# Experts' rows turned by DMA transposes, with a transfer of their own for token and gate, and 39 tiles of work

## Chip, cores and metric

One core of a Trainium2 chip runs the kernel. The metric is the device time of one execution in microseconds. The times of before are 730.1, 730.46 and 734.1 us, median 730.46.

## What is computed

A transformer layer on x of 8 x 512 tokens by 256. Attention and the mixture of experts both read the same normalised rows, and both are added to x:

```python
xn = _layernorm(x, axis=-1)
x = x + _L0_attn_ref(xn, ...) + _L0_ffn_ref(xn, Wg, W1, W2)

# _L0_ffn_ref: T = 4096 tokens, E = 8 experts, F = 512
probs = softmax(xt @ Wg)
# each expert picks its T // E most probable tokens; tok2exp is one expert for each token
for e in range(E):
    gate = jnp.where(tok2exp == e, weights, 0.0)
    h = jax.nn.gelu(xt @ W1[e], approximate=False) @ W2[e]
    out = out + gate[:, None] * h
```

So each token goes to one expert, and its row is multiplied by that expert's W1 (256 x 512) and W2 (512 x 256).

## The kernel before, in words

Five engines run programs written out by hand, one function for each (`sync` is SP, `gpsimd` is POOL, `scalar` is ACT, `vector` is DVE, `tensor` is PE), and keep in step by semaphores alone. The order of work on an engine is the order of the code.

First come the projections of all eight batches, then eight rounds of attention with the routing worked in between. The routing gives each token a place in a list `sorted_rows` in device memory, sorted by expert, in which each expert's part is filled up to a whole number of tiles of 128 rows. POOL scatters each token's row there (`scatter`, L551): 256 high halves and 256 low halves in fp16, then the token's number and its gate, 1032 bytes in all. Rows that no token takes hold a token number beyond the last (`NO_TOKEN`), for which gather and scatter do nothing. The list has TILES = 40 tiles. With 4096 tokens and eight experts, at most 32 + 7 = 39 of them can hold tokens.

The expert stage works through the list a tile of 128 rows at a time, with eight slots (q = s modulo 8) for the rows of tile s:

- SP: `load_tile` (L432) loads a tile's rows, tokens and gates in one transfer to `xs_sb`. Its wait is for the scatter of the tile that had the slot (`ob_out[q]`). The first eight loads stand ahead of the last store of x + attention (`store_sum(B - 1)`).
- PE: `turn_x` (L1218) turns the four 128 x 128 blocks of a tile with four transposes into a PSUM bank, `up` (L1228) multiplies with W1 in 24 matmuls (three products of the high and low halves), and `down` (L1242) with W2 in 12. In the loop the order is `down` of tile s, `up` of tile s+2, `turn_x` of tile s+3. At each head of eight tiles `experts_of` (L1224) reads and unpacks the experts' numbers.
- DVE: `take_x` (L992) copies the turned rows to `xT`, `low` (L996) makes the low half of the gelu's result, and `combine` (L1000) multiplies by the gate and adds the gathered row of x + attention.
- ACT: `gelu` (L715) and its high half (L718).
- POOL: `tile_c` (L592) gathers the tile's rows of x + attention by token, `scatter_c` (L599) scatters the finished rows to the output. The gather of tile s+6 is issued ahead of the scatter of tile s. The gather waits for the tile's load (`xs_in[q]`), the scatter for `combine`.

In the trace's names `pr_all` is the memory in which the stage's tiles lie (`xs_sb`, `xT`, `hg`, `hh`, `xg`, `ob`), `xnp` holds W1, `vt` and `qs` hold W2, and `ps` is PSUM.

Of the kernel before, what the change touches and what calls it, by code (L numbers as in the profile page):

```python
# [5 lines left out]
F32, F16, BF16 = mybir.dt.float32, mybir.dt.float16, mybir.dt.bfloat16  # L6
# [15 lines left out]
AHEAD = 6  # L22
TILES = NT + X
HG = 4
NG = H // HG
# [61 lines left out]
def layer(nc, x, w_kqv, b_kqv, w_proj, b_proj, slopes, wg, w1, w2, out):  # L87
# [3 lines left out]
    ws_d = nc.dram_tensor("expert_parts", [X, P, 2, 2, 1024], F16, kind="Internal").ap()  # L91
    xs_d = nc.dram_tensor("sorted_rows", [TILES * P, ROW // 2], I32, kind="Internal").ap()
    out_rows = out.rearrange("b s e -> (b s) e")
    xa_t = xa_d.rearrange("(b t p) e -> b p t e", p=P, t=TB)

    with ExitStack() as ctx:
# [86 lines left out]
        def cut(n_bytes, dt, pattern=None, **dims):  # L183
# [64 lines left out]
        pos_made, scattered, list_init, w1_in, w2_in = sem("pos_made"), sem("scattered"), sem("list_init"), sem("w1_in"), sem("w2_in")  # L248
        xs_in, tt_made, xT_made, h_made, hg_made, hh_made, hl_made, o_made, ob_made = (
            sems("xs_in", SLOTS), sem("tt_made"), sem("xT_made"), sem("h_made"), sem("hg_made"), sem("hh_made"),  # L250
            sem("hl_made"), sem("o_made"), sem("ob_made"))
# [24 lines left out]
        def _(sp):  # L276
# [161 lines left out]
            store_sum(B - 1)  # L438
            with sp.Fori(1, TILES // SLOTS) as k:
                for q in range(SLOTS):  # L440
                    sp.wait_ge(ob_out[q], k * 16)
                    load_tile(k * SLOTS + q, k, q)
            for q in range(SLOTS):
                sp.wait_ge(ob_out[q], 16 * (TILES // SLOTS))


        @block.gpsimd
        def _(pool):
# [102 lines left out]
            def scatter(t):  # L551
                pool.indirect_dma_start(out=xs_d, out_offset=bass.IndirectOffsetOnAxis(ap=pos[:, t:t + 1].bitcast(U32), axis=0),  # L552
                                        in_=xnp[:, t, :].bitcast(I32), in_offset=None).then_inc(scattered, 16)

            pool.wait_ge(bias_made, 1)
            for q in range(NQ):
                expert_low(q)
            pool.dma_start(xs_d.rearrange("(s p) c -> p s c", p=P),
                           empty[:, :].bitcast(I32)[:, None, :].broadcast_to([P, TILES, ROW // 2])).then_inc(list_init, 16)
# [32 lines left out]
            def tile_c(s, k, q):  # L592
                token = xs_sb[:, q, 2 * E:2 * E + 2].bitcast(U32)
                wait_apart(pool, xs_in[q], 16 * (k + 1))
                pool.indirect_dma_start(out=xg[:, q, :], out_offset=None, in_=xa_d,  # L595
                                        in_offset=bass.IndirectOffsetOnAxis(ap=token, axis=0),
                                        bounds_check=T - 1, oob_is_err=False).then_inc(xg_in[q], 16)

            def scatter_c(s, k, q):  # L599
                token = xs_sb[:, q, 2 * E:2 * E + 2].bitcast(U32)  # L600
                wait_apart(pool, ob_made, s + 1)
                pool.indirect_dma_start(out=out_rows, out_offset=bass.IndirectOffsetOnAxis(ap=token, axis=0),  # L602
                                        in_=ob[:, q, :], in_offset=None,
                                        bounds_check=T - 1, oob_is_err=False).then_inc(ob_out[q], 16)
# [3 lines left out]
            for q in range(AHEAD):  # L608
                tile_c(q, 0, q)
            with pool.Fori(0, TILES // SLOTS - 1) as k:  # L610
# [4 lines left out]
            k = TILES // SLOTS - 1  # L615
            for q in range(SLOTS):
                s2 = q + AHEAD
                if s2 < SLOTS:
                    tile_c(k * SLOTS + s2, k, s2)
                scatter_c(k * SLOTS + q, k, q)  # L620
# [3 lines left out]
        def _(act):  # L624
# [96 lines left out]
            gelu(1, 1)  # L721
            with act.Fori(1, TILES // 2) as k:
                for q in range(2):
                    gelu(2 * k + q, q)


        @block.vector
        def _(dve):
# [271 lines left out]
            def combine(s, k, q):  # L1000
                dve.wait_ge(o_made, s + 1)
                dve.wait_ge(xg_in[q], k * 16 + 16)
                after(dve, ob_out[q], k * 16)
                dve.scalar_tensor_tensor(out=ob[:, q, :], in0=bank[4 + q % 2][:, 0:E],  # L1004
                                         scalar=xs_sb[:, q, 2 * E + 2:].bitcast(F32), in1=xg[:, q, :],
                                         op0=ALU.mult, op1=ALU.add).then_inc(ob_made, 1)

            def steps(s, k, tiles, more=SLOTS):
                for q in range(tiles):
                    combine(s + q, k, q)  # L1010
                    if q < more + 1:
                        low(s + q + 1, (q + 1) % 2)
                    if q < more - 1 or more == SLOTS:
                        take_x(s + q + 3, (q + 1) % 2)

            invert(NG * B - 2)
            take_x(0, 0)
            take_x(1, 1)
            invert(NG * B - 1)
# [5 lines left out]
            low(0, 0)  # L1025
            take_x(2, 0)
            steps(0, 0, SLOTS)
            with dve.Fori(1, TILES // SLOTS - 1) as k:
                steps(k * SLOTS, k, SLOTS)
            steps(TILES - SLOTS, TILES // SLOTS - 1, SLOTS, SLOTS - 2)  # L1030


        @block.tensor
        def _(pe):
# [182 lines left out]

            def turn_x(s, k, q):  # L1218
                pe.wait_ge(xs_in[q], k * 16 + 16)
                for j in range(4):  # L1220
                    last = pe.transpose(bank[q % 2].bitcast(F16)[:, j * P:(j + 1) * P], xs_sb[:, q, j * P:(j + 1) * P], id16[:, :])
                last.then_inc(tt_made, 1)

            def experts_of(k, count=SLOTS):  # L1224
                code = pe.value_load(codes[0:1, bass.ds(k, 1)], min_val=0, max_val=X ** SLOTS - 1)
                return [pe.snap((code // X ** j) % X, min_val=0, max_val=X - 1) for j in range(count)]

            def up(s, q, e):  # L1228
                pe.wait_ge(xT_made, s + 1)
                after(pe, hg_made, s - 1)  # L1230
                terms = [(0, 0), (0, 1), (1, 0)]
                for f in range(FC):
                    for k in range(EC):
                        for j, (a_, b_) in enumerate(terms):
                            c0 = k * FF + f * P
                            last = pe.matmul(bank[2 + q][:, f * P:(f + 1) * P],  # L1236
                                             w1_sb[:, bass.ds(e, 1), a_, c0:c0 + P].rearrange("p x w -> p (x w)"),
                                             xT[:, q, b_ * EC + k, :], start=(k == 0 and j == 0),
                                             stop=(k == EC - 1 and j == 2))
                last.then_inc(h_made, 1)  # L1240
# [15 lines left out]
            pe.wait_ge(exp_made, NSJ * NG * B)  # L1256
            turn_x(0, 0, 0)
            turn_x(1, 0, 1)
            pe.wait_ge(w1_in, 32)
            first = experts_of(0, 2)  # L1260
            up(0, 0, first[0])
            turn_x(2, 0, 2)
# [4 lines left out]
            up(1, 1, first[1])  # L1267
            pe.wait_ge(w2_in, 32)
            pe.wait_ge(y_copied, NG * B)

            def steps(s, k, more=SLOTS):
                experts = experts_of(k) + (experts_of(k + 1, 2) if more == SLOTS else [])
                for q in range(SLOTS):
# [3 lines left out]
                    if q < more - 1 or more == SLOTS:  # L1277
                        turn_x(s + q + 3, k + (q + 3) // SLOTS, (q + 3) % SLOTS)

            steps(0, 0)  # L1280
            with pe.Fori(1, TILES // SLOTS - 1) as k:
                steps(k * SLOTS, k)
            steps(TILES - SLOTS, TILES // SLOTS - 1, SLOTS - 2)


# [20 lines left out]
```

## Time and profile before

| | us |
|---|---|
| median of three runs | 730.46 |
| the profiled execution, its own time | 731.07 |
| its span, first to last instruction | 729.0 |
| mean granted TensorE clock | 0.945 of full speed |
| PE busy in the span | 573.8 |
| DVE | 431.7 |
| ACT | 332.8 |
| POOL | 331.3 |

The profile is of one execution. Its span ends 2.07 us short of its own time, which is 0.6 us above the median. Busy time of an engine over the span mixes stages with different limits, so each stage has to be read by itself: the expert stage is the last 180 us. The profile's clock is that which TensorE was granted, as a share of 2.4 GHz. Waits are inferred from semaphore events: a wait for several is put down to the one that came last. DMA-issuing instructions of SP are shown with the time in which they are issued; a transfer's time to landing runs from the start of its issue.

### The profile page before, as it was taken

The numbers are of one execution on the slowest core, as the hardware profiler recorded it, in microseconds if no ns is written. First come the engines' busy times: TensorE is split into PE (matmuls) and PEld (weight loads), VectorE is DVE, ScalarE is ACT, GpSimd is POOL, SyncE is SP. The second block draws the span as 40 slices with busy tenths as digits, with TensorE's granted clock in tenths as the row PEclk, the third lists the DMA queues.
The fourth block names the chain that finished last, engine by engine and source line by source line (L and its number), as shares of the span: only waits on it lengthen the run. The fifth ranks groups of instructions, "written<-read, shape, count | busy, mean of one in ns | idle before, by whom it ended". The sixth has DMA issues, their size and how long they took to land.

```text
span 729.0 us, 13950 instructions
## 1 busy us (share of the span) xinstructions
PE 573.8 (79%) x4711; PEld 350.5 (48%) x4712; DVE 431.7 (59%) x861; ACT 332.8 (46%) x625; POOL 331.3 (45%) x483
## 2 busy tenths in 40 slices
PE   1977586668879788788759798786887699898992
PEld 1544353334435345345325345343246587787882
DVE  4663447959995994995995775762122243343441
ACT  3463553146754645644634465655651232332330
POOL 5556111223542433433522375985632655565651
PEclk9999799879999989999989999998899899999997
DMA  4799685853322331421511342523673233333310
GB/s 130 205 226 172 227 286 190 246 159 90 106 83 73 118 95 54 142 70 54 161 51 42 114 140 86 182 99 109 220 285 111 84 99 87 99 99 112 98 54 1
DMA packets 79687, 92.14 MB, mean 126 GB/s; under 512 B 10562, under 2 KB 68867, under 8 KB 79623
## 3 DMA queue, kind: packets, MB, share of 16 engines
q1 hardware_dynamic: 69264, 69.82, 32.5%
q0 software_dynamic: 6672, 17.91, 7.8%
q10 hardware_dynamic: 3696, 3.67, 1.9%
q8 instruction: 35, 0.57, 0.4%
q14 instruction: 20, 0.16, 0.1%
HBM read 49.60 MB, written 40.18 MB: 123 GB/s over the span
## 4 chain that ended last, share of the span: by engine, by line
PE 48%; DVE 24%; POOL 9%; issue 7%; DMA 4%; ACT 4%; SPq 2%; POOLq 0%; DVEq 0%; ACTq 0%
DVE mx L821 10%; PE ps L1236 10%; PE ps L1137 8%; PE ps L1248 8%; PE ps L1041 6%; PE ps L1123 5%; PE ps L1112 4%; PE ps L1093 3%; POOL sorted_rows L552 3%; DVE mx L816 2%; POOL yn L549 2%; POOL pr_all L575 2%; ACT pr_all L633 2%; PE ps L1090 1%; ACT pr_all L705 1%
## 5 line engine op out<-in xcount | busy, mean ns | idle before, releaser
L705 ACT ACTIVATE pr_all<-ps 128x512 f32<-128x512 f32 x320 | 180.8, 597 | 194.8 <-PE ps L1112 193.2
L821 DVE TENSOR_REDUCE mx<-ps 128x2 f32<-128x768 f32 (+1 forms) x192 | 157.3, 858 | 35.1 <-PE ps L1093 34.1
L575 POOL TENSOR_SCALAR_AFFINE_SELECT pr_all<-pr_all 128x384 f32<-128x384 f32 x128 | 64.2, 526 | 172.9 <-ACT pr_all L705 172.8
L1112 PE MATMUL ps<-qs,ks 128*128 128x512 f16 (+2 forms) x448 | 115.0, 332 | 14.3 <-ACT pr_all L705 6.6
L1093 PE MATMUL ps<-ks,qs 128*128 128x384 f16 (+3 forms) x512 | 117.0, 314 | 0.0
L1090 PE MATMUL ps<-maxmask,idb 128*128 128x256 bf16 (+1 forms) x320 | 83.8, 262 | 24.6 <-DVE mx L821 20.5
L1123 PE MATMUL ps<-pr_all,vt 128*17 128x512 f32 (+3 forms) x1024 | 85.6, 454 | 10.9 <-POOL pr_all L578 10.9
L1236 PE MATMUL ps<-pr_all,xnp 128*128 128x128 f16 x960 | 82.7, 228 | 0.7 <-DVE pr_all L994 0.6
L1137 PE MATMUL ps<-wp,yn 128*128 128x256 f32 x256 | 70.1, 402 | 13.4 <-DVE xr L846 8.0
L1236 PEld LDWEIGHTS ps<-pr_all,xnp 128*128 x960 | 69.0, 100 | 13.9 <-issue 1.3
L715 ACT ACTIVATE pr_all<-ps 128x512 f32<-128x512 f32 x40 | 23.9, 597 | 110.7 <-PE ps L1236 110.7
L1248 PE MATMUL ps<-vt,pr_all 128*128 x320 | 61.7, 281 | 13.5 <-DVE pr_all L998 7.0
L1112 PEld LDWEIGHTS ps<-qs,ks 128*128 128x128 f16 x448 | 38.5, 100 | 68.7 <-ACT pr_all L705 35.3
L1137 PEld LDWEIGHTS ps<-wp,yn 128*128 128x128 f32 x256 | 46.3, 194 | 37.5 <-issue 18.9
L595 POOL DMA_INDIRECT pr_all<-x_plus_attention,pr_all x40 | 42.0, 1050 | 46.5 <-DMA pr_all<-sorted_rows 35.9
L1093 PEld LDWEIGHTS ps<-ks,qs 128*128 128x128 f16 x512 | 51.9, 101 | 19.3 <-issue 3.3
L1090 PEld LDWEIGHTS ps<-maxmask,idb 128*128 128x128 bf16 x320 | 32.0, 101 | 52.7 <-DVE mx L821 28.0
L549 POOL TENSOR_TENSOR yn<-ysb,rec_wide 128x512 f32<-128x512 f32 x32 | 40.7, 1270 | 33.4 <-PE ps L1137 28.8
L1004 DVE SCALAR_TENSOR_TENSOR pr_all<-ps,pr_all 128x256 f32<-128x256 f32 x40 | 19.4, 484 | 55.8 <-PE ps L1248 48.1
L840 DVE STREAM_TRANSPOSE rec_wide<-rec 128x512 f32<-128x512 f32 x32 | 22.8, 711 | 49.0 <-POOL yn L549 48.4
L602 POOL DMA_INDIRECT out_dram<-pr_all x40 | 42.1, 1054 | 19.1 <-issue 10.4
L795 DVE SCALAR_TENSOR_TENSOR pr_all<-ps,bqk,pr_all 128x512 f16<-128x512 f32 x32 | 23.6, 746 | 42.5 <-ACT pr_all L658 42.5
(178 smaller groups left out, 852.4 us busy)
## 6 DMA issues: line engine op xcount, KB each, us to landing
qs<-q_parts SPq DMA_DIRECT2D x64, 100.0 KB
ks<-k_parts SPq DMA_DIRECT2D x64, 96.0 KB
sorted_rows<-ecmp POOLq DMA_DIRECT2D x1, 5160.0 KB, 22.4
pr_all<-sorted_rows SPq DMA_DIRECT2D x40, 129.0 KB, 2.1
k_parts<-pr_all SPq DMA_DIRECT2D x16, 256.0 KB, 3.1
q_parts<-pr_all SPq DMA_DIRECT2D x16, 256.0 KB, 2.8
xr<-in_L_attn_x_dram SPq DMA_DIRECT2D x8, 512.0 KB, 4.3
w_h<-in_L_ffn_W_dram SPq DMA_DIRECT2D x16, 256.0 KB, 3.5
```

What stands on the lines that cost most here:

```text
L549: pool.tensor_tensor(yn[:, G % NG, :], ysb[:, G % 2, :], rec_wide[:, :], ALU.mult).then_inc(y_normal, 1)
L575: pool.affine_select(out=v, in_=v, compare_op=ALU.is_ge, fill=0.0, base=0, pattern=[[0, 3], [1, P]], channel_multiplier=-1).then_inc(sel_m ...
L705: act.activation(dst, src, ACT.Exp, scale=SCORE).then_inc(exp_made, 1)
L821: last = dve.tensor_reduce(mx[:, n1 % 2, :, 2 * g + c, t], ps[:, 2 * (u % 2):2 * (u % 2) + 2, c0:c0 + w], AX, ALU.max)
L1041: last = pe.matmul(out, lhs(a_, k), rhs(b_, k), start=(k == 0 and j == 0), stop=(k == EC - 1 and j == 2))
L1090: pe.matmul(diag, idb[:, :], maxmask[:, None, :].broadcast_to([P, len(ends), P]), start=True, stop=False, skip_group_check=True)
L1093: last = pe.matmul(dst[:, c0:c0 + w], qs[:, p1, e, 2 * g + i, P * t:P * (t + 1)], ks[:, p1, 2 * g + i, 0:w], start=False, stop=True, skip_ ...
L1112: last = pe.matmul(out, ks[:, p, c, t * P:(t + 1) * P], rhs, start=True, stop=True, skip_group_check=True)
L1123: last = pe.matmul(bank[6][32 * h:32 * h + VW, t * P:S], vt[:, n, t, g * HG + h, :], pr_all[:, HG * (g % 2) + h, W_AT[t]:W_AT[t] + S - t * ...
L1137: last = pe.matmul(dst, yn[:, g, t * P:(t + 1) * P], wp[:, g, :], start=(begin and g == 0), stop=(g == NG - 1), skip_group_check=True)
L1236: last = pe.matmul(bank[2 + q][:, f * P:(f + 1) * P], w1_sb[:, bass.ds(e, 1), a_, c0:c0 + P].rearrange("p x w -> p (x w)"), xT[:, q, b_ * ...
L1248: last = pe.matmul(bank[4 + q][:, 0:E], hh[:, q, a_, f * P:(f + 1) * P], w2p[b_][:, bass.ds(e, 1), f * E:(f + 1) * E].rearrange("p x w -> ...
```

## The change

`sorted_rows` is the same memory, now declared as fp16. `load_tile` issues two transfers: a DMA transpose that reads a tile's 128 rows by 512 halves and writes them turned, as four blocks of 128 x 128, straight into `xT`, which now has eight slots and a semaphore for each (`xT_in`); and behind it a transfer of the 8 bytes of token and gate of each row into `token`, with the semaphore `xs_in`. `turn_x` on PE and `take_x` on DVE are gone, and `up` waits for `xT_in`. POOL's gather waits for the token's transfer, and SP's wait for the slot (`ob_out[q]`) is as it was. All loops over tiles run over WORK = 39: four rounds of eight and seven more.

```diff
 TILES = NT + X
+
+WORK = TILES - 1
...
-    xs_d = nc.dram_tensor("sorted_rows", [TILES * P, ROW // 2], I32, kind="Internal").ap()
+    xs_d = nc.dram_tensor("sorted_rows", [TILES * P, ROW], F16, kind="Internal").ap()
+    xs_words = xs_d.bitcast(I32)
...
-        xs_sb = cut(8 * ROW * 2, F16, "p (q c) -> p q c", q=8)
-        xT = cut(2 * 4 * P * 2, F16, "p (q a c) -> p q a c", q=2, a=4)
+        xT = cut(8 * 4 * P * 2, F16, "p (q a c) -> p q a c", q=8, a=4)
+        token = cut(8 * 2 * 4, I32, "p (q c) -> p q c", q=8)
...
             def load_tile(s, k, q):
-                sp.dma_start(xs_sb[:, q, :].bitcast(I32), xs_d[bass.ds(s * P, P), :]).then_inc(xs_in[q], 16)
+                sp.dma_start_transpose(out=xT[:, q], in_=xs_d[bass.ds(s * P, P), 0:2 * E]).then_inc(xT_in[q], 16)
+                sp.dma_start(token[:, q, :], xs_words[bass.ds(s * P, P), E:E + 2]).then_inc(xs_in[q], 16)
...
-            with sp.Fori(1, TILES // SLOTS) as k:
+            with sp.Fori(1, WORK // SLOTS) as k:
                 for q in range(SLOTS):
                     sp.wait_ge(ob_out[q], k * 16)
                     load_tile(k * SLOTS + q, k, q)
+            for q in range(WORK % SLOTS):
+                sp.wait_ge(ob_out[q], 16 * (WORK // SLOTS))
+                load_tile(WORK // SLOTS * SLOTS + q, WORK // SLOTS, q)
...
-                token = xs_sb[:, q, 2 * E:2 * E + 2].bitcast(U32)
                 wait_apart(pool, xs_in[q], 16 * (k + 1))
...
-            def take_x(s, q):
-                dve.wait_ge(tt_made, s + 1)
-                dve.tensor_copy(xT[:, q].rearrange("p a n -> p (a n)"), bank[q].bitcast(F16)[:, 0:512]).then_inc(xT_made, 1)
...
-            def turn_x(s, k, q):
-                pe.wait_ge(xs_in[q], k * 16 + 16)
-                for j in range(4):
-                    last = pe.transpose(bank[q % 2].bitcast(F16)[:, j * P:(j + 1) * P], xs_sb[:, q, j * P:(j + 1) * P], id16[:, :])
-                last.then_inc(tt_made, 1)
...
-            def up(s, q, e):
-                pe.wait_ge(xT_made, s + 1)
+            def up(s, k8, q8, e):
+                q = q8 % 2
+                pe.wait_ge(xT_in[q8], k8 * 16 + 16)
...
-            def steps(s, k, more=SLOTS):
-                experts = experts_of(k) + (experts_of(k + 1, 2) if more == SLOTS else [])
-                for q in range(SLOTS):
+            def steps(s, k, tiles=SLOTS):
+                experts = experts_of(k) + (experts_of(k + 1, 2) if tiles == SLOTS else [])
+                for q in range(tiles):
                     down(s + q, q % 2, experts[q])
-                    if q < more:
-                        up(s + q + 2, q % 2, experts[q + 2])
-                    if q < more - 1 or more == SLOTS:
-                        turn_x(s + q + 3, k + (q + 3) // SLOTS, (q + 3) % SLOTS)
+                    if q + 2 < tiles or tiles == SLOTS:
+                        up(s + q + 2, k + (q + 2) // SLOTS, (q + 2) % SLOTS, experts[q + 2])
```

The gather, the scatter and `combine` read token and gate from `token` in place of `xs_sb`; ACT's loop and POOL's are shortened to 39 tiles in the same way.

On SP the instructions of a slot in its loop stood before as these (an ISA row works out a register, here the address of the tile; L433 is `load_tile`):

```order
L433 ISA
L433 DMA pr_all<-sorted_rows 128x258
L433 ISA
L433 DMA pr_all<-sorted_rows 128x258
L433 ISA
```

and stand now, in the loop of the changed kernel, as these (L436 and L437 are the two transfers of `load_tile`):

```order
L436 ISA
L436 DMA_TRANSPOSE pr_all<-sorted_rows 128x4x128
L437 ISA
L437 DMA pr_all<-sorted_rows 128x2
L436 ISA
```

Each slot has the transpose ahead, and the transfer for which POOL's gather waits comes second.

On PE, between an `up` (L1236) and the next `down` (L1248) in the first round of eight tiles, this stood before:

```order
L1236 ISA
L1236 MATMUL ps<-pr_all,xnp 128x128
L1221 MATMUL ps<-id,pr_all 128x128 x4
L1248 ISA
L1248 MATMUL ps<-vt,pr_all 128x256
```

and the same place of the changed kernel (L1228 is the matmul of `up`, L1240 that of `down`) is:

```order
L1228 ISA
L1228 MATMUL ps<-pr_all,xnp 128x128
L1240 ISA
L1240 MATMUL ps<-vt,pr_all 128x256
L1240 REGISTER_ALU
```

The four transposes of L1221 are gone and `down` follows `up` directly.

## Rows read from the trace of the kernel before

**Rows 1.** Window of the stage: length, busy PE, PEld, DVE, ACT, POOL, clock, DMA share, GB/s

```profile
650.00:700.00 50.00, 47.33 (x540) 40.90 (x540) 20.08 (x41) 16.59 (x28) 29.63 (x29) 0.97 0.32 94
```

**Rows 2.** Chain of waits, 650 to 668 us: start, duration, what

```profile
655.76 1.90 PE ps L1236 x24
657.66 0.22 PE ps L1221 x4
657.89 1.31 PE ps L1248 x12
...
661.30 1.86 issue
663.17 2.74 PE ps L1248 x12
```

**Rows 3.** POOL's timeline: start, duration, what, idle before and its releaser

```profile
588.85 1.01 POOL L602 DMA_INDIRECT out_dram<-pr_all  x1 [0.30 <-issue]
...
632.69 1.01 POOL L602 DMA_INDIRECT out_dram<-pr_all  x1 [0.31 <-issue]
...
638.03 1.03 POOL L595 DMA_INDIRECT pr_all<-x_plus_attention,pr_all  x1 [1.67 <-DMA pr_all<-sorted_rows]
639.36 1.22 POOL L602 DMA_INDIRECT out_dram<-pr_all  x1 [0.30 <-issue]
...
691.09 1.01 POOL L602 DMA_INDIRECT out_dram<-pr_all  x1 [0.30 <-issue]
```

**Rows 4.** Timeline of SP's queue in the loop: loads of tiles 21 and 38

```profile
635.25 0.33 SPq L433 DMA_DIRECT2D pr_all<-sorted_rows  x1
...
693.85 0.33 SPq L433 DMA_DIRECT2D pr_all<-sorted_rows  x1
```

**Rows 5.** POOL's waits, 580 to 729 us: in total, times, longest

```profile
POOL pr_all L595 <- DMA pr_all<-sorted_rows: 35.9, 16, 3.4
...
POOL out_dram L602 <- DVE pr_all L1004: 8.4, 5, 2.4
```

**Rows 6.** The page's section 6: KB each, median us to landing

```profile
pr_all<-sorted_rows SPq DMA_DIRECT2D x40, 129.0 KB, 2.1
...
xr<-in_L_attn_x_dram SPq DMA_DIRECT2D x8, 512.0 KB, 4.3
```

**Rows 7.** Chain of waits at the end, 690 to 717.3 us

```profile
707.65 1.87 PE ps L1236 x24
...
711.05 1.74 PE ps L1236 x24
```

**Rows 8.** Chain of waits at the start of the stage, 546 to 576 us

```profile
548.92 3.79 DMA pr_all<-sorted_rows
...
554.16 2.74 PE ps L1236 x24
556.90 0.33 PE ps L1221 x4
...
565.01 2.92 DMA x_plus_attention<-xr
```

**Rows 9.** Timeline of SP's queue at the start of the stage

```profile
548.92 3.83 SPq L433 DMA_DIRECT2D pr_all<-sorted_rows  x8
```

**Rows 10.** SP's transfers into qs: issue durations min/median/max in ns

```profile
L334 SPq DMA_DIRECT2D qs<-q_parts x64: 279/367/381, 76.6 to 462.3; - x64
```

**Rows 11.** SP's zeroing transfers (64x8x512, 512 pieces): issue and landing

```profile
L298 SPq DMA_DIRECT2D qs<-ecmp x4: 677/1490/2588, 29.6 to 33.8; - x4
...
DMA to landing us min/median/max: 7.9/10.9/12.3
```

**Rows 12.** SP's loads of x (128x4x256, 512 pieces): issue

```profile
L347 SPq DMA_DIRECT2D xr<-in_L_attn_x_dram x8: 372/389/390, 117.8 to 548.5; - x8
```

**Rows 13.** SP's transfers of 8 KB: issue and landing

```profile
L391 SPq DMA_DIRECT2D qs<-cc x32: 514/591/1554, 140.0 to 498.5; - x32
...
DMA to landing us min/median/max: 1.8/2.2/8.6
```

More of the change, by code:

```diff
@@ L551, in scatter @@
             def scatter(t):
-                pool.indirect_dma_start(out=xs_d, out_offset=bass.IndirectOffsetOnAxis(ap=pos[:, t:t + 1].bitcast(U32), axis=0),
+                pool.indirect_dma_start(out=xs_words, out_offset=bass.IndirectOffsetOnAxis(ap=pos[:, t:t + 1].bitcast(U32), axis=0),
                                         in_=xnp[:, t, :].bitcast(I32), in_offset=None).then_inc(scattered, 16)
@@ L592, in tile_c @@
             def tile_c(s, k, q):
-                token = xs_sb[:, q, 2 * E:2 * E + 2].bitcast(U32)
                 wait_apart(pool, xs_in[q], 16 * (k + 1))
                 pool.indirect_dma_start(out=xg[:, q, :], out_offset=None, in_=xa_d,
-                                        in_offset=bass.IndirectOffsetOnAxis(ap=token, axis=0),
+                                        in_offset=bass.IndirectOffsetOnAxis(ap=token[:, q, 0:1].bitcast(U32), axis=0),
                                         bounds_check=T - 1, oob_is_err=False).then_inc(xg_in[q], 16)
             def scatter_c(s, k, q):
-                token = xs_sb[:, q, 2 * E:2 * E + 2].bitcast(U32)
                 wait_apart(pool, ob_made, s + 1)
-                pool.indirect_dma_start(out=out_rows, out_offset=bass.IndirectOffsetOnAxis(ap=token, axis=0),
+                pool.indirect_dma_start(out=out_rows, out_offset=bass.IndirectOffsetOnAxis(ap=token[:, q, 0:1].bitcast(U32), axis=0),
                                         in_=ob[:, q, :], in_offset=None,
@@ L609, in _ @@
                 tile_c(q, 0, q)
-            with pool.Fori(0, TILES // SLOTS - 1) as k:
+            with pool.Fori(0, WORK // SLOTS) as k:
                 for q in range(SLOTS):
@@ L614, in _ @@
                     scatter_c(k * SLOTS + q, k, q)
-            k = TILES // SLOTS - 1
-            for q in range(SLOTS):
+            k = WORK // SLOTS
+            for q in range(WORK % SLOTS):
                 s2 = q + AHEAD
-                if s2 < SLOTS:
+                if s2 < WORK % SLOTS:
                     tile_c(k * SLOTS + s2, k, s2)
@@ L721, in _ @@
             gelu(1, 1)
-            with act.Fori(1, TILES // 2) as k:
+            with act.Fori(1, WORK // 2) as k:
                 for q in range(2):
                     gelu(2 * k + q, q)
+            gelu(WORK - 1, (WORK - 1) % 2)
         @block.vector
@@ L1004, in combine @@
                 dve.scalar_tensor_tensor(out=ob[:, q, :], in0=bank[4 + q % 2][:, 0:E],
-                                         scalar=xs_sb[:, q, 2 * E + 2:].bitcast(F32), in1=xg[:, q, :],
+                                         scalar=token[:, q, 1:2].bitcast(F32), in1=xg[:, q, :],
                                          op0=ALU.mult, op1=ALU.add).then_inc(ob_made, 1)
-            def steps(s, k, tiles, more=SLOTS):
+            def steps(s, k, tiles=SLOTS):
                 for q in range(tiles):
                     combine(s + q, k, q)
-                    if q < more + 1:
+                    if q + 1 < tiles or tiles == SLOTS:
                         low(s + q + 1, (q + 1) % 2)
-                    if q < more - 1 or more == SLOTS:
-                        take_x(s + q + 3, (q + 1) % 2)
             invert(NG * B - 2)
-            take_x(0, 0)
-            take_x(1, 1)
             invert(NG * B - 1)
@@ L1025, in _ @@
             low(0, 0)
[L1026 to L1030, printed above, removed]
+            steps(0, 0)
+            with dve.Fori(1, WORK // SLOTS) as k:
+                steps(k * SLOTS, k)
+            steps(WORK // SLOTS * SLOTS, WORK // SLOTS, WORK % SLOTS)
         @block.tensor
@@ L1237, in up @@
                                              w1_sb[:, bass.ds(e, 1), a_, c0:c0 + P].rearrange("p x w -> p (x w)"),
-                                             xT[:, q, b_ * EC + k, :], start=(k == 0 and j == 0),
+                                             xT[:, q8, b_ * EC + k, :], start=(k == 0 and j == 0),
                                              stop=(k == EC - 1 and j == 2))
@@ L1256, in _ @@
             pe.wait_ge(exp_made, NSJ * NG * B)
-            turn_x(0, 0, 0)
-            turn_x(1, 0, 1)
             pe.wait_ge(w1_in, 32)
             first = experts_of(0, 2)
-            up(0, 0, first[0])
-            turn_x(2, 0, 2)
+            up(0, 0, 0, first[0])
             pe.wait_ge(xadd_made, TB * (B - 1))
@@ L1266, in _, with steps @@
                     project(B - 1, t, groups, bank[7 - 2 * (t // 2)][:, t % 2 * E:(t % 2 + 1) * E], begin=(t % 2 == 0))
-            up(1, 1, first[1])
+            up(1, 0, 1, first[1])
             pe.wait_ge(w2_in, 32)
             pe.wait_ge(y_copied, NG * B)
-            def steps(s, k, more=SLOTS):
-                experts = experts_of(k) + (experts_of(k + 1, 2) if more == SLOTS else [])
-                for q in range(SLOTS):
+            def steps(s, k, tiles=SLOTS):
+                experts = experts_of(k) + (experts_of(k + 1, 2) if tiles == SLOTS else [])
+                for q in range(tiles):
                     down(s + q, q % 2, experts[q])
-                    if q < more:
-                        up(s + q + 2, q % 2, experts[q + 2])
-                    if q < more - 1 or more == SLOTS:
-                        turn_x(s + q + 3, k + (q + 3) // SLOTS, (q + 3) % SLOTS)
+                    if q + 2 < tiles or tiles == SLOTS:
+                        up(s + q + 2, k + (q + 2) // SLOTS, (q + 2) % SLOTS, experts[q + 2])
             steps(0, 0)
-            with pe.Fori(1, TILES // SLOTS - 1) as k:
+            with pe.Fori(1, WORK // SLOTS) as k:
                 steps(k * SLOTS, k)
-            steps(TILES - SLOTS, TILES // SLOTS - 1, SLOTS - 2)
+            steps(WORK // SLOTS * SLOTS, WORK // SLOTS, WORK % SLOTS)
 _INS = ['L0_attn_x', 'L0_attn_W_kqv', 'L0_attn_b_kqv', 'L0_attn_W_proj', 'L0_attn_b_proj', 'L0_attn_slopes',
```

8 lines of the change are left out of this document (4 added, 4 removed).

## Prediction

> **What bounds the kernel now.** I read the windows first, then the chain of waits, then who waits for whom, then the timelines of POOL and SP. The change touches only the expert stage, about 549 to 718 us of the span. In its middle TensorE is busy for 47.33 of 50 us at a granted clock of 0.97 [rows 1]. The chain of waits is almost TensorE alone: for each tile a `down` of 1.31 us, an `up` of 1.90 us and four transposes that add 0.22 us, one tile every 3.4 us, and at each head of eight tiles 1.86 us in which nothing runs [rows 2]. So TensorE bounds the stage.
>
> A second chain runs nearly as fast beside it, and the whole prediction hangs on it. A row slot is loaded again only once the scatter of the tile that had it has landed, and GpSimd (POOL) issues gather and scatter by turns, gather s+6 ahead of scatter s. So scatter 13 must land, SP must load tile 21, the load must land, POOL must issue gather 21, and only then comes scatter 15. The rows give the times: scatter 13 at 632.69 [rows 3], the load of its slot at 635.25 [rows 4], gather 21 at 638.03, scatter 15 at 639.36 [rows 3]. That is 6.67 us for two tiles. Over the stage, from scatter 2 at 588.85 to scatter 30 at 691.09 [rows 3], it is 102.24 / 28 = 3.65 us a tile. POOL waits for those loads 16 times, 35.9 us in all, and only 5 of its scatters wait for VectorE's result, 8.4 us in all, mostly in the last tiles [rows 5]. So POOL already runs as fast as its own loop lets it, behind TensorE. TensorE doesn't feel it because gathers and loads are made six to eight tiles ahead: the load of tile 38 is issued at 693.85 [rows 4] and lands 2.1 us later [rows 6], at 695.95, and TensorE takes tile 38's `up` at 707.65 [rows 7]. The cushion is 11.7 us.
>
> **What the change takes away.** All durations are from the profiled execution, 731.07 us with a span of 729.0; the median shown is 730.46, so 0.6 us comes off at the end.
>
> 1. *Start.* Now the first load lands 3.79 us after 548.92; then come two tiles' transposes, VectorE's copies and, at 554.16, the first `up`; a third tile's transposes take 0.33 us behind it [rows 8]. After the change the first `up` waits for the DMA alone. If that lands 0.6 us later than a plain load (below), `up` starts at 553.3: 0.85 us gained, and 0.33 us with it, 1.2 us in all. The projection, the store of the sum and POOL's clearing follow `up` on TensorE's queue, so both chains shift by it.
> 2. *Transposes.* Between tile 3 and the `up` of tile 38 TensorE makes 36 groups of four: 36 x 0.22 = 7.9 us.
> 3. *The 40th tile.* `up` 38 and `up` 39 start 3.4 us apart (707.65, 711.05 [rows 7]). 39 tiles take 3.4 us less.
> 4. *VectorE's copies* (one a tile) and the PSUM banks freed: nothing, VectorE is busy for 20.08 of 50 us [rows 1]. Moving `up` 1 behind no copy: nothing, since TensorE waits for POOL's first gather there in any case.
>
> If nothing else moved, the gain would be 1.2 + 7.9 + 3.4 = 12.5 us.
>
> **What it adds, on SP's queue and in POOL's loop.** SP now issues two transfers for each tile, the transpose ahead of the token. POOL's gather waits for the token. Call D the time by which the token lands later after its slot is freed than the plain load does now, and L the same for the turned rows. D goes into POOL's loop once in two tiles, 14 times between scatter 2 and scatter 30. The `up` of tile 38 would come at 707.65 - 1.2 - 7.9 = 698.55, and its rows at 695.95 - 1.2 = 694.75 before anything is added. So 3.8 us of cushion are left, and TensorE waits 14 D + L - 3.8 where that is above zero.
>
> No transpose by DMA is in this trace, so D and L are bounded. SP's issue: eight plain loads take 3.83 us, 0.48 each with the gap [rows 9]; the shortest issue on this queue is 0.28 and one with 512 pieces, as the transpose has in pieces of 256 bytes, has a median of 1.49 [rows 10, 11]. I take the plain load's 0.48: the loads of x, with 512 pieces too, are issued in 0.39 [rows 12]. Landing: no less than the 1.8 to 2.2 us of a small transfer [rows 13], no more than the 4.3 us of the load of x, which has the same 512 pieces with four times the bytes [rows 6]. The bytes are those of the plain load (2.1 us) and the pieces are small, so I stay near it: 2.7 us, L = 0.6. The token is issued 0.48 late and stands behind the transpose's pieces on the same DMA engines, for another 0.3: D = 0.8. The ends are D = 0.3, L = -0.2 and D = 2.5, L = 2.2 (landing after 4.3, the token 0.3 behind).
>
> The sum: 14 x 0.8 + 0.6 - 3.8 = 8.0 us of waiting eat most of 12.5 us; 4.5 us remain. 731.07 - 4.5 = 726.6, less 0.6: **726.0 us**. At the lower end the wait is 0.2 us and the time 718.2. At the upper end it is 33.4 us and the time 751.4. A wait of 16.3 with L included, D about 1.1, gives nothing.
>
> SP's queue at the start: sixteen issues at 0.48 end at about 556.6, and the store of the sum behind them is wanted only at 565.01 [rows 8], so it is not delayed until one issue takes some 1.5 us.
>
> The trace's plain load of 129 KB lands in 2.1 us, and nothing in it says what turning costs. The Trainium skill, in "DMA: Bandwidth & Descriptors", section "Latency and other measured facts", gives 261 GB/s for a DMA transpose whose rows aren't contiguous, as they are not here. As an estimate from that page, 128 KB would take 0.5 us of transfer, D would be near 0.6, L near 0.1 and the time 722.7.
>
> **The rivals.**
> - *R1, POOL's loop becomes the bound in earnest (slower).* The place is the wait for the token ahead of each gather. It decides from D = 1.1 on. For it: the loop is already at 3.65 us a tile, against 3.4 and the heads' share on TensorE; the transpose has four times the pieces of the plain load; the token has 128 pieces of 8 bytes. Against it: issue and landing of other transfers with 512 pieces are not far from the plain load's. At D = 1.8, L = 1.5 it is 25.2 + 1.5 - 3.8 - 12.5 = +10.4, so 740.9; the range of this case is 730 to 751.
> - *R2, turning is slow by itself.* Each tile's blocks then go through one after another, loads and tokens arrive at the pace of the transposer, and DMA engines that gather and scatter need are held. From rows its price runs from the upper end above to the 7.9 us in which the fastest transfer of 512 pieces lands when its queue is crowded [rows 11]: L = 5.8, D = 6.1, 85.4 + 5.8 - 3.8 - 12.5 = +74.9, so 805. The Trainium skill speaks for this one: "VectorE: DVE Perf Modes", section "The three transpose paths", gives 1309 ns for 128x128 by DMA against 390 on TensorE. Four such blocks in a row would by an estimate from that page give 786; no row here shows it.
> - *R3, the cushion holds (clearly faster).* If the token, small as it is, lands quickly and isn't held up by the transpose, D stays below 0.4 and TensorE goes on setting the pace: 718 to 720. For it: a transfer of 8 KB has landed in 1.8 us [rows 13]. Against it: the token is issued second.
>
> **How the numbers follow.** A run of this kernel can tell about 0.5%, 3.65 us, from no change. The forecast (D from 0.4 to 1.1, 720 to 730) has 0.40, R3 0.14, R1 0.33, R2 0.13. Faster by more than 0.5% needs D below 0.86 or so: R3 and two thirds of the forecast, 0.41. Within 0.5% is D from 0.86 to about 1.35: the rest of the forecast and some of R1, 0.20. Slower: 0.39. The range goes from R3's end to just beyond R1's, 717 to 754, and leaves out R2 and a little more. The forecast's own range is 720 to 730.
>
> **What would show it.** Right: no matmul of the transposes, a gap near zero between `up` and `down`; the transposes' issue near 0.33 us and landing near 2.7; the token 0.8 us later after the scatter than the load was; the distance of scatter 2 from scatter 30 near 102 + 11 = 113 us; and TensorE waiting for the turned rows some 8 us in the last third of the stage, not before. Wrong: an issue of the transpose above 1 us, or a landing beyond 4 us (R1, R2); POOL's waits for the token not growing (R3). Another thing would break the sum: after 1.86 us without work one `down` took 2.74 us instead of 1.31 [rows 2], so a TensorE that waits each tile may be granted the lower clock and lose more than the wait.

## The result, and the profile after

The changed kernel takes 737.77 us (median of 32 runs, 729.69 to 742.51), the kernel before beside it 730.11 (32 runs, 725.62 to 735.43). The ratio is 1.0088 with a 95% interval of 1.0067 to 1.011: 0.9% slower, where 726.0 and faster was forecast. The profiled execution took 734.23 us with a span of 732.2, so it is one of the quicker ones, 3.5 us below the median. The changed kernel's runs lie 12.8 us apart, those of the kernel before 9.8.

The windows of the stage, to be read beside [rows 1] (the same columns):

```profile
600.00:650.00 50.00, 45.16 (x471) 37.20 (x472) 14.07 (x26) 15.83 (x27) 23.57 (x23) 0.97 0.38 88
650.00:700.00 50.00, 43.18 (x444) 34.90 (x441) 14.09 (x26) 15.68 (x26) 24.84 (x24) 0.97 0.35 88
```

TensorE's busy time in 650 to 700 us fell from 47.33 to 43.18 us, VectorE's from 20.08 to 14.09. Both have less to do, and the stage is no shorter: the time has become waiting. The page's summary of the chain that ended last says where:

```profile
PE 27%; DVE 24%; DMA 13%; POOL 11%; issue 10%; SPq 10%; ACT 3%; POOLq 1%; DVEq 0%; ACTq 0%
DVE mx L827 11%; PE ps L1134 7%; PE ps L1038 5%; DMA out_dram<-pr_all 5%; PE ps L1120 5%; SPq L436 5%; DMA pr_all<-sorted_rows 4%; PE ps L1109 4%; PE ps L1090 3%; POOL sorted_rows L559 3%; DVE mx L822 3%; POOL pr_all L601 2%; POOL yn L556 2%; SPq L313 2%; POOL pr_all L582 1%
```

Transfers, SP's issue of the transpose (L436) and POOL now stand in it. In the chain of the kernel before TensorE filled this stage [rows 2]. One turn of the loop in order of time (start, duration, what):

```profile
644.06 2.44 DMA out_dram<-pr_all
...
646.62 1.19 SPq L436
...
648.00 2.47 DMA pr_all<-sorted_rows
...
651.32 0.56 POOL pr_all L601
...
652.65 2.45 DMA out_dram<-pr_all
```

The reader should see a closed circle: scatter lands in 2.44 us, the transpose is issued for 1.19, then the token's transfer is issued and lands in 2.47, POOL's gather follows, and the next scatter but one begins. From 644.06 to 652.65 it is 8.59 us for two tiles. The turn in [rows 3, 4] took 6.67. These are single turns; the mean over the stage follows from POOL's timeline.

It gives the pace from scatter 2 to scatter 30, and the end:

```profile
587.56 1.01 POOL L607 DMA_INDIRECT out_dram<-pr_all  x1 [0.30 <-issue]
...
705.06 1.01 POOL L607 DMA_INDIRECT out_dram<-pr_all  x1 [0.30 <-issue]
...
712.84 1.03 POOL L601 DMA_INDIRECT pr_all<-x_plus_attention,pr_all  x1 [0.30 <-issue]
...
721.97 0.98 POOL L607 DMA_INDIRECT out_dram<-pr_all  x1 [0.30 <-issue]
```

That is 117.5 us against 102.24 in [rows 3], 15.3 more in 14 turns (8.39 us a turn against 7.30): **D was 1.09 us**, forecast 0.8. The last gather comes at 712.84, and seven scatters follow it at 1.3 us each. VectorE's last result, and at the start of the stage SP's first transpose and TensorE's first `up`, stand in the timelines as

```profile
548.33 1.33 SPq L436 DMA_TRANSPOSE pr_all<-sorted_rows  x1
...
552.63 0.57 PE L1228 MATMUL ps<-pr_all,xnp 128*128 128x128 f16 x5 [2.13 <-DMA pr_all<-sorted_rows]
...
719.39 0.48 DVE L1006 SCALAR_TENSOR_TENSOR pr_all<-ps,pr_all 128x256 f32<-128x256 f32 x1 [1.70 <-PE ps L1240]
```

The sixteen issues of the first eight tiles fill SP's queue at the start, and the last store of x + attention goes out straight behind them:

```profile
563.59 0.58 SPq L437 DMA_DIRECT2D pr_all<-sorted_rows  x1
564.22 0.43 SPq L399 DMA_DIRECT2D x_plus_attention<-xr  x1
```

That is 15.89 us behind the first load's issue; in the kernel before it was 16.09 [rows 8]. So TensorE's first `up` came 0.94 us sooner, but the store, for which POOL waits before its gathers, only 0.2.

SP's two transfers, issue and landing (durations in ns, landings in us):

```profile
L436 SPq DMA_TRANSPOSE pr_all<-sorted_rows x39: 1188/1192/2493, 548.3 to 708.6; - x39
...
DMA to landing us min/median/max: 2.6/2.9/4.7
```

```profile
L437 SPq DMA_DIRECT2D pr_all<-sorted_rows x39: 412/427/1140, 549.7 to 709.8; - x39
...
DMA to landing us min/median/max: 1.7/1.9/3.5
```

The transpose lands in 2.9 us, forecast 2.7. Its issue holds SP for 1.19 us; 0.48 with the gap was forecast, and an issue above 1 us was one of the prediction's signs of being wrong. D can be read from these rows too: in the turn above the token is issued 1.38 us behind the transpose's start (646.62, 648.00), and it lands in 1.9 us where the plain load took 2.1 [rows 6], so some 1.2 us later in all. The 0.3 us that the forecast had for standing behind the transpose's pieces doesn't show. Who waited for whom, for POOL and TensorE from 575 us on:

```profile
POOL pr_all L601 <- DMA pr_all<-sorted_rows: 50.4, 22, 4.3
...
POOL pr_all L601 <- DVE pr_all L1006: 4.2, 2, 2.4
```

```profile
PE ps L1240 <- issue: 7.3, 6, 2.1
PE ps L1228 <- DMA pr_all<-sorted_rows: 4.6, 4, 1.8
PE ps L1240 <- DVE pr_all L1000: 1.3, 1, 1.3
```

POOL's wait for the token grew from 35.9 us [rows 5] to 50.4. TensorE waits 4.6 us for turned rows where 8 were forecast, mostly at 690, 700 and 709 us, in the last third, as forecast.

### The profile page after: what moved, and what is told of

It is laid out like the page before. It is cut to its first block, busy times and chain, and to the rows that moved or that the text cites. A ratio compares the mean times of both kernels' runs of the same rounds, so it can differ in the third digit from the quotient of the medians.

```text
span 732.2 us, 13506 instructions
## 1 busy us (share of the span) xinstructions
PE 569.3 (78%) x4515; PEld 341.4 (47%) x4516; DVE 413.3 (56%) x819; ACT 331.5 (45%) x623; POOL 327.3 (45%) x481
## 4 chain that ended last, share of the span: by engine, by line
PE 27%; DVE 24%; DMA 13%; POOL 11%; issue 10%; SPq 10%; ACT 3%; POOLq 1%; DVEq 0%; ACTq 0%
DVE mx L827 11%; PE ps L1134 7%; PE ps L1038 5%; DMA out_dram<-pr_all 5%; PE ps L1120 5%; SPq L436 5%; DMA pr_all<-sorted_rows 4%; PE ps L1109 4%; PE ps L1090 3%; POOL sorted_rows L559 3%; DVE mx L822 3%; POOL pr_all L601 2%; POOL yn L556 2%; SPq L313 2%; POOL pr_all L582 1%
## 5 line engine op out<-in xcount | busy, mean ns | idle before, releaser
L1109 PE MATMUL ps<-qs,ks 128*128 128x512 f16 (+2 forms) x448 | 115.9, 335 | 15.3 <-ACT pr_all L710 6.5
L1228 PE MATMUL ps<-pr_all,xnp 128*128 128x128 f16 x936 | 80.0, 230 | 6.9 <-DMA pr_all<-sorted_rows 6.7
L1240 PE MATMUL ps<-vt,pr_all 128*128 x312 | 63.2, 289 | 17.1 <-DVE pr_all L1000 7.9
L1228 PEld LDWEIGHTS ps<-pr_all,xnp 128*128 x936 | 67.1, 100 | 20.1 <-issue 9.0
L601 POOL DMA_INDIRECT pr_all<-x_plus_attention,pr_all x39 | 40.3, 1033 | 61.6 <-DMA pr_all<-sorted_rows 50.4
L1120 PEld LDWEIGHTS ps<-pr_all,vt 128*17 128x17 f32 x1024 | 24.3, 98 | 50.3 <-issue 30.0
```

The source lines that it names most:

```text
L1109: last = pe.matmul(out, ks[:, p, c, t * P:(t + 1) * P], rhs, start=True, stop=True, skip_group_check=True)
L1120: last = pe.matmul(bank[6][32 * h:32 * h + VW, t * P:S], vt[:, n, t, g * HG + h, :], pr_all[:, HG * (g % 2) + h, W_AT[t]:W_AT[t] + S - t * ...
L1228: last = pe.matmul(bank[2 + q][:, f * P:(f + 1) * P], w1_sb[:, bass.ds(e, 1), a_, c0:c0 + P].rearrange("p x w -> p (x w)"), xT[:, q8, b_ * ...
L1240: last = pe.matmul(bank[4 + q][:, 0:E], hh[:, q, a_, f * P:(f + 1) * P], w2p[b_][:, bass.ds(e, 1), f * E:(f + 1) * E].rearrange("p x w -> ...
```

## Experiments

All times are medians, ratios are to the kernel before on the same chip with their 95% interval. The theory after the result was: what SP issues ahead of the token goes into POOL's loop, once in two tiles. The rivals were that turning itself is slow or crowds the DMA engines, and that SP's queue is full.

**1. The token first.** The same two transfers, in the other order.

```diff
 def load_tile(s, k, q):
-    sp.dma_start_transpose(out=xT[:, q], in_=xs_d[bass.ds(s * P, P), 0:2 * E]).then_inc(xT_in[q], 16)
     sp.dma_start(token[:, q, :], xs_words[bass.ds(s * P, P), E:E + 2]).then_inc(xs_in[q], 16)
+    sp.dma_start_transpose(out=xT[:, q], in_=xs_d[bass.ds(s * P, P), 0:2 * E]).then_inc(xT_in[q], 16)
```

> The changed kernel with the two transfers of each tile swapped on SP: the token's first, the transpose behind it. Theory (the issue of the transpose, 1.19 us, stands ahead of the token in the loop of scatter, load and gather): the token is issued as early as the plain load was, scatter 2 to scatter 30 takes 102 us or less again instead of 117.5, TensorE is the bound and the stage ends some 12 us before that of the kernel before: 718 us, 0.983 of before. Rival A (turning itself, or its traffic, slows the loads and the gathers): the order matters little and the time stays at 733 to 738. Rival B (SP's queue is too full, 1.97 us a tile): small gain, 730 to 735.

Measured: 724.48 us, 0.9933 (0.9903 to 0.9964). Scatter 2 to scatter 30 is 103.33 us again. The order alone is worth 13 us, with every byte and every transpose still there, so neither the turning nor its traffic was what made the changed kernel slower. But 718 was expected, and the gain over the kernel before is only that of the next experiment and 1.2 us. Something else of the 12.5 us was missing.

**2. 39 tiles alone**, in the kernel before: the loops of all engines as in the change, nothing else.

```diff
-            with sp.Fori(1, TILES // SLOTS) as k:
+            with sp.Fori(1, WORK // SLOTS) as k:
...
-            steps(TILES - SLOTS, TILES // SLOTS - 1, SLOTS - 2)
+            steps(WORK // SLOTS * SLOTS, WORK // SLOTS, WORK % SLOTS)
```

> The kernel before with 39 tiles of work and nothing else changed. Both theories expect the 3.4 us between two ups in the chain of waits to go: 727 us, 0.995 of before. If the last tile was hidden behind POOL's last scatters, nothing: 1.000.

Measured: 725.72 us, 0.9937 (0.9909 to 0.9965), 3.9 us less. The tile's price was right.

**3. Late loads without a transpose**, in the kernel before.

```diff
             def load_tile(s, k, q):
+                for j in range(3):
+                    sp.dma_start(small[:, q, j, :], xs_d[bass.ds(s * P, P), E:E + 2]).then_inc(small_in[q], 16)
                 sp.dma_start(xs_sb[:, q, :].bitcast(I32), xs_d[bass.ds(s * P, P), :]).then_inc(xs_in[q], 16)
```

> The kernel before, with three transfers of 8 bytes a row (to a buffer that nothing reads) issued on SP ahead of each tile's load. No transpose by DMA in it. Theory (POOL's loop pays for what SP issues ahead of the load): three issues of about 0.45 us make the load some 1.35 us late, scatter 2 to scatter 30 takes 102 + 14 x 1.35 = 121 us, the cushion of some 10 us is used up and the rest shows: 738 to 742 us, 1.01 to 1.015 of before. Rival A (it is the turning that costs): almost nothing, 0.998 to 1.003 of before.

Measured: 748.32 us, 1.0258 (1.0208 to 1.0309). Scatter 2 to scatter 30 takes 124.28 us, forecast 121. So three useless transfers of 1 KB a tile cost 18.7 us, and the load itself still lands in 2.1 us: what delays it is the issues ahead of it, and the mechanism needs no transpose. The time rose by more than the 8 to 12 us forecast. Scatter 2 comes at 591.62, 2.8 us later than in the kernel before, which is part of it; the rest was not taken apart.

**4. Gathers 4 tiles ahead**, the token still behind the transpose.

```diff
-AHEAD = 6
+AHEAD = 4
```

> The changed kernel with gathers 4 tiles ahead instead of 6 (AHEAD = 4), the token still behind the transpose. Theory (the loop scatter s, load s+8, gather s+8, scatter s+8-AHEAD sets the pace): the loop now spans four tiles instead of two, so it allows some 2.1 us a tile and POOL's own issues of 2.65 us a tile or TensorE's 3.4 set the pace: 718 us, 0.983 of before. Rival A (turning or its traffic): no change against the changed kernel, 733 to 738. Rival B (SP's queue too full): the same 733 to 738.

Measured: 725.29 us, 0.9946 (0.9913 to 0.9979). With the gather of tile s+4 ahead of scatter s, the circle goes round once in four tiles. Who POOL waits for has turned over:

```profile
POOL out_dram L607 <- DVE pr_all L1006: 50.8, 33, 4.7
...
POOL out_dram L607 <- DMA pr_all<-sorted_rows: 1.1, 1, 1.1
```

33 scatters wait for VectorE's result (50.8 us), and a load is waited for once, 1.1 us. SP issues as much as before, so its queue was not full. Two cures that have nothing in common stop at the same 724 to 725 us, though 718 was expected of both: below that TensorE sets the pace.

**5. The transposes put back on TensorE**, into the kernel with the token first, on data that nobody reads.

```diff
                     if q + 2 < tiles or tiles == SLOTS:
                         up(s + q + 2, k + (q + 2) // SLOTS, (q + 2) % SLOTS, experts[q + 2])
+                    if q + 3 < tiles or tiles == SLOTS:
+                        for j in range(4):
+                            pe.transpose(bank[(q + 1) % 2].bitcast(F16)[:, j * P:(j + 1) * P], id16[:, :], id16[:, :])
```

> The kernel with the token first, and on TensorE four transposes of the identity (into a bank that nothing reads) put back behind each up, where the tile's own transposes stood before. They wait for nothing and nobody waits for them. Theory (TensorE's instruction stream needs that time anyway before a down: without the transposes each down began 0.10 to 0.23 us after the up with nothing on the engine and took 1.48 us in the chain instead of 1.31): the time between two downs stays 3.42 us, the time stays at that of the kernel with the token first, 0.993 of before within 0.003. Rival (four transposes cost 0.22 us a tile, as the prediction had it): 36 x 0.22 = 7.9 us more, 732 us, 1.004.

Measured: 723.42 us, 0.9929 (0.9901 to 0.9957). Four transposes a tile cost nothing that the intervals can tell (they leave some 3 us open; 7.9 was forecast). The chain of waits of the kernel with the token first (`up` is L1228, `down` L1240) and of this one (the transposes are L1268) show why:

```profile
665.81 1.83 PE ps L1228 x24
667.64 0.09 issue
667.74 1.48 PE ps L1240 x12
669.22 1.84 PE ps L1228 x24
```

```profile
668.37 1.80 PE ps L1228 x24
670.17 0.22 PE ps L1268 x4
670.39 1.38 PE ps L1240 x12
671.78 1.84 PE ps L1228 x24
```

Without transposes the `down` starts after a gap of 0.10 us and takes 1.48; with them it starts at once and takes 1.38 here, 1.31 in [rows 2]. Without transposes it is 1.48 + 1.84 + 0.10 = 3.42 us from one `down` to the next; in [rows 2], with them, 657.89 to 661.30, 3.41 us.

**6. The weights at a fixed address.** Every tile is multiplied with expert 0's weights, so the output is that of expert 0 for all tokens; the experts' numbers are still read.

```diff
-                                             w1_sb[:, bass.ds(e, 1), a_, c0:c0 + P].rearrange("p x w -> p (x w)"),
+                                             w1_sb[:, 0:1, a_, c0:c0 + P].rearrange("p x w -> p (x w)"),
...
-                                         w2p[b_][:, bass.ds(e, 1), f * E:(f + 1) * E].rearrange("p x w -> p (x w)"),
+                                         w2p[b_][:, 0:1, f * E:(f + 1) * E].rearrange("p x w -> p (x w)"),
```

> The kernel with the token first, in which every tile is multiplied with the weights of expert 0, at an address that is fixed when the program is built, so the register instructions between the matmuls of up and down are gone (the experts' numbers are still read and unpacked at each head of eight tiles). The output is that of expert 0 for every token. Theory (TensorE's instruction stream with its register instructions sets the pace of a tile): up and down together fall below 3.2 us a tile and the gap ahead of down goes; if the loads of POOL's loop let it, 38 x 0.2 = 8 us less than with the token first, 716 us, 0.982 of before. Rival (the matmuls themselves set it): 3.4 us a tile as before, 724 us, 0.993.

Measured: 716.66 us, 0.9817 (0.9776 to 0.9858). `up` now takes 1.51 us in its timeline instead of 2.0, and TensorE waits 18.8 us for turned rows: POOL's loop (104.32 us from scatter 2 to 30) has become the bound again. The changed kernel's trace has 16 register instructions for the 24 matmuls of an `up`, in the row of the queue that feeds TensorE's weight loads (PEldq):

```profile
L1228 PEldq FUSED_REGOPS  x624: 46/46/165, 552.5 to 714.2; - x156
```

In this experiment and in 11 there are none. A single weight load takes 96 to 98 ns (median) in experiment 1, here and in 11, so it isn't the weights that load faster.

**7. The transpose in two halves**, in the kernel with the token first.

```diff
-                sp.dma_start_transpose(out=xT[:, q], in_=xs_d[bass.ds(s * P, P), 0:2 * E]).then_inc(xT_in[q], 16)
+                for h in range(2):
+                    sp.dma_start_transpose(out=xT[:, q, 2 * h:2 * h + 2], in_=xs_d[bass.ds(s * P, P), h * E:(h + 1) * E]).then_inc(xT_in[q], 16)
```

> The kernel with the token first, each tile's transpose split into two of 128 rows by 256 columns. Measures what the issue of a transpose costs: if it goes by the amount turned, 2 x 0.6 us and the same time as with the token first, 724 us; if it is fixed, 2 x 1.19 us, SP is then busy for 2.7 us a tile beside the token's issue, just under the 3.4 us of TensorE: 724 to 730 us.

Measured: 736.4 us, 1.0095 (1.0066 to 1.0124).

```profile
L438 SPq DMA_TRANSPOSE pr_all<-sorted_rows x78: 1167/1174/2077, 546.6 to 699.9; - x78
```

```profile
POOL pr_all L613 <- DMA x_plus_attention<-xr: 22.6, 1, 22.6
...
POOL pr_all L602 <- DMA pr_all<-sorted_rows: 25.4, 14, 3.3
```

Half the amount takes 1.17 us to issue, the whole 1.19: the price is for the instruction. In the loop this does no harm (scatter 2 to 30: 101.19 us). Most of the 12 us are lost at the start, where sixteen transposes now stand on SP's queue ahead of the last store of x + attention: POOL waits 22.6 us for it, against 14.9 in experiment 1, and scatter 2 comes at 594.43 instead of 585.34. The upper end of the expectation missed this.

**8. One more small transfer between transpose and token**, in the changed kernel.

```diff
                 sp.dma_start_transpose(out=xT[:, q], in_=xs_d[bass.ds(s * P, P), 0:2 * E]).then_inc(xT_in[q], 16)
+                sp.dma_start(small[:, q, :], xs_words[bass.ds(s * P, P), E:E + 2]).then_inc(small_in[q], 16)
                 sp.dma_start(token[:, q, :], xs_words[bass.ds(s * P, P), E:E + 2]).then_inc(xs_in[q], 16)
```

> The changed kernel (token behind the transpose) with one more small transfer between the two, to a buffer that nothing reads, so that only the token's issue comes later, by 0.45 to 0.6 us. Theory (POOL's loop carries whatever SP issues ahead of the token, once in two tiles): scatter 2 to scatter 30 takes 14 x 0.5 = 7 us more than in the changed kernel and, the cushion being spent there, the time rises by the same: 744 us, 1.019 of before. Rival (the slow part is the transposes' own transfer or their crowding of the DMA engines): no more than 1 us beside the changed kernel, 738 us.

Measured: 746.0 us, 1.0234 (1.0202 to 1.0266). Scatter 2 to 30 takes 124.01 us, 6.5 more than in the changed kernel; 7 was expected. The time is 8.2 us above it, but this can't be put down to the loop alone. The 24 issues at the start hold back the last store of x + attention as in experiment 7 (POOL waits 15.8 us for it, in the changed kernel 13.0), and scatter 2 comes 5.9 us later (593.41 against 587.56). It is the distance from scatter 2 to 30 that bears the theory out.

**9. AHEAD = 4 in the kernel before** (the edit of experiment 4).

> The kernel before with gathers 4 tiles ahead instead of 6, nothing else. Theory (before the change POOL's loop was close behind TensorE but did not hold it up): no change, 0.997 to 1.003 of before, while POOL's waits for loads (35.9 us) turn into waits for VectorE. If the loop did cost something before too, it is faster by some us.

Measured: 730.61 us, 1.0011 (0.9988 to 1.0033). POOL's waits turned over as expected:

```profile
POOL out_dram L602 <- DVE pr_all L1004: 53.5, 36, 4.7
```

The near miss of POOL's loop cost the kernel before nothing.

**10. Both cures** (the edits of 1 and 4).

> The changed kernel with both cures, the token first and AHEAD = 4. Theory (each cure alone already leaves TensorE as the bound): no more than either alone, 724 us, 0.993 of before; TensorE still has 3.4 us between two downs. If the two cures had each freed half of the loop, 720 or less.

Measured: 724.94 us, 0.9935 (0.9917 to 0.9954), no more than either alone. This version is faster than both kernels.

**11. Expert 0's weights and AHEAD = 4** (the edits of 1, 4 and 6; the output is again that of expert 0).

> The kernel with the fixed weights of expert 0 (token first) and AHEAD = 4; the output is that of expert 0 for every token. With AHEAD = 6 TensorE waited 18.8 us for turned rows there, because the loop gave it a tile only each 3.7 us. Theory: with the loop relaxed TensorE runs at its own pace, up 1.5 and down 1.3 us, some 2.85 us a tile and 0.25 for the heads, 3.1 us a tile: some 15 us less than with AHEAD = 6, 703 us, 0.964 of before. Rival (a down needs the gelu of its tile from ACT and VectorE, 2.8 us behind its up, and that latency sets 3.4 us a tile): 712 to 717 us.

Measured: 694.51 us, 0.9526 (0.9508 to 0.9544), 9 us below what was expected. Its chain of waits:

```profile
634.50 1.34 PE ps L1228 x24
635.84 1.32 PE ps L1240 x12
637.17 1.34 PE ps L1228 x24
638.51 1.03 issue
639.54 1.48 PE ps L1240 x12
```

`up` takes 1.34 us and `down` 1.32 with nothing between, 2.66 us a tile, and the head of eight tiles 1.03. Against experiment 10, whose tile has 1.83 + 0.10 + 1.48, the same matmuls are 30.4 us quicker.

## Why the prediction was wrong, step by step

- **The view of two chains close together was right**, and R1, with its place at the token's wait, is what happened. The step that failed first is the price of the transpose's issue on SP: "I take the plain load's 0.48". It is 1.19 us, with its gap 1.39. The row with 1.49 [rows 11] was there as an upper bound; I chose by the loads of x with 512 pieces, but a transpose is another instruction, and its issue goes neither by pieces nor by bytes (experiment 7). D came to 1.09 us, and experiments 1, 3, 4 and 8 show that this loop cost the time: take the issue from ahead of the token, or widen the circle, and 12 to 13 us are gone; put issues there without any transpose, and they come.
- **That the time lies in R1's range of 730 to 751 is in part luck.** By the prediction's own sum D = 1.09 gives no change. D and L explain 4.3 of the 11.8 us between the forecast and the time; the rest lay outside the sum.
- **"36 x 0.22 = 7.9 us" failed altogether.** The transposes stood in the chain of waits for 0.22 us a tile, but TensorE needs this time ahead of a `down` in any case. Experiment 5 shows that putting them back costs nothing that can be told. Experiments 6 and 11 change only the address of the weights, and with it every register instruction between the matmuls, and a tile falls from 3.41 to 2.66 us: the pace was that of TensorE's instruction stream. Which part of it (the register instructions' own time, or the reading of more instructions) was not separated. This error did not move the forecast of 726.0: where TensorE waits for its rows in any case, what it gains in pace is waited away. Without the 7.9 the cushion is 11.7, the waiting 11.2 + 0.6 - 11.7 = 0.1 and the gain 4.6 - 0.1, the same 4.5 us. It is R3 and the lower end of the range that fell with it: once D was out of the way (experiment 1) the gain ended at 5 us and not at 12.5.
- **The 40th tile held, the start in part.** The 40th tile: 3.4 forecast, 3.9 measured in experiment 2. The start: the first `up` began 5.24 us after the first load's issue [rows 8], now 4.30, so 0.94 gained where 0.85 was forecast. But the prediction let both chains shift by 1.2, and said that SP's queue would not delay the store of the sum. It came to the edge of that: the store follows the last of the sixteen issues without a gap and gained 0.2 us. Experiments 1 and 2 differ by 1.2 us, which their intervals can't tell from nothing.
- **The sum by the measured terms.** With D = 1.09 and L = 0.8 the waiting is 15.3 + 0.8 - 3.8 = 12.3 us against 12.5 taken away, a gain of 0.2 us. The profiled execution is 3.2 us slower than that of before. Its last wait for rows, and the `up` of the same tile 37 in the chain of the kernel before, are

```profile
704.89 2.49 SPq L436 DMA_TRANSPOSE pr_all<-sorted_rows  x1
...
708.99 2.53 PE L1228 MATMUL ps<-pr_all,xnp 128*128 128x128 f16 x24 [1.78 <-DMA pr_all<-sorted_rows]
711.31 0.42 PE L1240 MATMUL ps<-vt,pr_all 128*128 x1
```

```profile
704.22 0.75 PE ps L1236 x12
```

  so this `up` came 4.8 us later. The transpose it waited for was one of four in 39 whose issue took 1.8 to 2.5 us. Behind this `up` the missing tile saves 3.4 us, and 0.8 are lost where the next `down` ran at 0.42 us a matmul instead of 0.27, at the lower clock (granted 0.66 from 710 to 715 us, 1.00 in the kernel before). So VectorE's last result came 2.2 us later (719.39 against 717.21). Another 1.2 lie behind it, because POOL still has its scatters to issue: the last begins 2.6 us after that result, in the kernel before 1.37; 0.2 come back at the very end. Neither the long issue nor the clock nor this end of POOL's chain was in my sum. That the median lies another 3.5 us above the profiled run stays open: no profile shows such a run.
- **R2 didn't come.** The four blocks land in 2.9 us with 1.19 of issue among them. The page of the Trainium skill that spoke for it ("VectorE: DVE Perf Modes", "The three transpose paths", 1309 ns for one block) does not add up block by block here: four of them would be 5.2 us. The 786 that the prediction drew from it isn't worked out there; a landing of 5.2 us by the rule of its upper end (L = 3.1, D = 3.4) gives some 765.
- **R3 didn't come** as the kernel stands; with the token first D is gone, and even then the gain ends at 5 us.
- The rate in the Trainium skill's other page, "DMA: Bandwidth & Descriptors", section "Latency and other measured facts", doesn't contradict a landing of 2.9 us: of what is left after the issue, 0.5 us of transfer is a small part. The time by it, 722.7, was further off than the forecast, because the issue on SP decided.
- Two slips in the working change nothing: "a wait of 16.3" is 14 D + L, of which 12.5 would be waited; and a landing in 1.8 us makes L -0.3, not -0.2.

## What to carry to other kernels

When two transfers for one slot go out on one queue, the one that a loop waits for goes first; and the price to ask of a transfer is its issue, which here was about three times that of a plain one (1.19 against 0.34 to 0.43 us) at both sizes tried. Ask also what else stands behind those issues on the queue: experiments 7 and 8 lost time at the start, not only in the loop. Where a loop runs through a slot's release, its load and another engine's order of work, write down how many tiles one turn spans: with four instead of two the same latencies cost nothing. And an operation that stands in the chain of waits is not yet worth its time there: put it back, or take the work beside it away, before you count on it.

## What the runs showed of the hardware

- A DMA transpose from device memory (128 rows x 512 halves) held SP's queue for 1.19 us, one of 128 x 256 for 1.17, beside 0.33 to 0.43 us for a plain transfer. It landed in 2.9 us (median).
- A transfer of 8 bytes for each of 128 rows landed in 1.9 us, one of 129 KB in 2.1: from 1 to 129 KB the bytes hardly count.
- Matmuls whose weights lie at an address from a register ran at 3.41 us for 36 (3.42 in experiment 1), and at 2.66 us with a fixed address (experiment 11). The gap at a head of eight tiles, in which the experts' numbers are read and unpacked, was 1.03 us there, against 2.0 to 2.1 in experiment 1 with the addresses from registers.
